# A convolution and gated feed-forward kernel: staging of the first group over DRAM, work reordered, SiLU in one operation

### What is the reference?

```python
def _L0_cond_ref(x, c, weight, c_weight, bias):
    out = lax.conv_general_dilated(x, weight, window_strides=(1,), padding=[(4, 4)],
                                   dimension_numbers=('NCH', 'OIH', 'NCH'), feature_group_count=4)
    ctx = jnp.einsum('nd,od->no', c, c_weight)
    return out + ctx[:, :, None] + bias[None, :, None]

def _L0_ffn_ref(x, W_gate, W_up, W_down):
    xt = x.reshape(-1, x.shape[-1])
    gate = jax.nn.silu(xt @ W_gate.T)
    y = gate * (xt @ W_up.T) @ W_down.T
    return y.reshape(x.shape[:-1] + (W_down.shape[0],))

x = x + _L0_ffn_ref(_L0_cond_ref(x, cond_128, fside_S_0, ...), W_gate, W_up, W_down)
```

### What was edited?

Group 0, staging: chunks 0 and 2 go as a whole to a DRAM tensor `turned` and come back turned, two DMAs for a chunk in place of eight; chunks 1 and 3 keep one DMA for a window, four of them now from ScalarE's queue. Bias: four one-column products at the start make a column of the bias, and ScalarE adds it when it copies the context out of the bank. Order: the weights' T's of block 1 come ahead of the operand sums, the reordering of the Toeplitz blocks stands between the two plain halves, and the parts of `K_S3` and `K_S4` move back. SiLU: one ScalarE operation in place of a sigmoid and a VectorE product, in all groups.

```diff
+        turned = nc.dram_tensor("turned", [2, JJ, R, CG, P], F32, kind="Internal").ap()
...
-        STAGED = JJ * LD
+        def staged_count(g, i):
+
+            return LD * (JJ * g + (JJ if i % 2 == 1 else 1))
...
+            def spill(i):
+
+                sp.wait_ge(conv_out, 2 * i + 3)
+                sp.dma_start(turned[i // 2].rearrange("w r o n -> (r o) w n"), windows(0, i)[:, :, :]).then_inc(spilled, LD)
+
+            def fetch(i):
+                sp.wait_ge(spilled, LD * (i // 2 + 1))
+                sp.dma_start(stage[:, i, :, :].rearrange("p o n -> p (o n)"), turned[i // 2].rearrange("w r o n -> (w r) (o n)")
+                             ).then_inc(staged[i], LD)
...
             load_nat(1)
-            for k in range(STEPS - 1):
-                stage_step(0, k)
+            spill(0)
+            stage_step(0, 2)
+            fetch(0)
+            stage_step(0, 3)
+            spill(2)
+            sp.wait_ge(conv_out, CPG - 1)
+            for w in range(2):
+                stage_window(sp, 0, KC - 1, w)
+            fetch(2)
             sp.wait_ge(conv_out, CPG)
-            for w in range(WB, JJ - 2):
+            for w in range(WB, WB + 2):
                 stage_window(sp, 0, KC - 1, w)
             load_nat(2)
...
                 for f in range(FC):
-                    if g == 0 and f + 2 < FC:
+                    if g == 0 and 0 < f < FC - 2:
                         wrap(f + 2)
                     if g == 0 and f + 1 < FC:
                         mix_t(f + 1)
+                        if f == 0:
+                            wrap(2)
                         mix_t_lo(f + 1)
...
                 pe.transpose(up_ps[:, 0:CH], ctx_w_nat, ident[0:CH, 0:CH])
-                pe.transpose(gate_ps[:, 0:P], cond_nat, ident[:]).then_inc(ctx_mm, 1)
+                pe.transpose(gate_ps[:, 0:P], cond_nat, ident[:])
+                pe.wait_ge(consts, 8)
+                for g in range(G):
+                    mm = pe.matmul(gate_ps[:, P + g:P + g + 1], bias_rep[:, g, :], ones[:, 0:1], start=True, stop=True, skip_group_check=True)
+                mm.then_inc(ctx_mm, 1)
...
             def ctx_products(groups):
                 pe.wait_ge(ctx_w_ready, 1)
                 pe.wait_ge(cond_ready, 1)
-                pe.wait_ge(consts, 8)
                 if groups[0] > 0:
                     pe.wait_ge(t_lo_done, 1)
                 for g in groups:
-                    to = ctx_bank(g)[:, g * P:(g + 1) * P]
-                    pe.matmul(to, ctx_w_rep[:, g, :, :], cond_t, start=True, stop=False)
-                    mm = pe.matmul(to, bias_rep[:, g, :], ones, start=False, stop=True)
+                    mm = pe.matmul(ctx_bank(g)[:, g * P:(g + 1) * P], ctx_w_rep[:, g, :, :], cond_t, start=True, stop=True)
                 mm.then_inc(ctx_mm, 1)
...
-                pe.wait_ge(g_done[1], 1)
+                pe.wait_ge(ctx_done, 2)
                 for grp in range(1, G):
-                    to = conv_ps if grp == G - 1 else xt_ps
-                    at = (grp - 1) % 2 * QN * CG
-                    mm = pe.matmul(to[:, at:at + QN * CG], reorder[:], toep[:, grp, :, :], start=True, stop=True)
+                    at, q = (grp - 1) * QN * CG, min(QN, TOK // CG - (grp - 1) * QN)
+                    mm = pe.matmul(xt_ps[:, at:at + q * CG], reorder[:], toep[:, grp, 0:q, :], start=True, stop=True)
+                    if q < QN:
+                        mm = pe.matmul(setup_a[:, 0:(QN - q) * CG], reorder[:], toep[:, grp, q:QN, :], start=True, stop=True)
                 mm.then_inc(toep_mm, 1)
...
                     elif f == 1:
-                        pe.wait_ge(ctx_done, 2)
+                        pe.wait_ge(toep_done, 3)
...
             def first_half():
                 pe.wait_ge(t_lo_done, 1)
+                pe.wait_ge(w_made[RAW_A1], 1)
+                plain(RAW_A1, RAW_A1, second_ps, True, parts=(0,))
+                ctx_products(range(1, G))
+                plain(RAW_A1, RAW_A1, second_ps, True, parts=(1,))
                 pe.wait_ge(conv_out, CPG)
-                pe.wait_ge(w_made[RAW_A1], 1)
-                plain(RAW_A1, RAW_A1, second_ps, True)
                 pe.wait_ge(w_made[K_S4], 1)
                 plain(RAW_A1, None, third_ps, True, product_done[5])
                 plain(RAW_B1, RAW_A1, chain_ps[0], True, product_done[0])
...
             turn_gate(1)
-            ctx_products(range(1, G))
+            turn_up(1)
             first_half()
-            turn_up(1)
+            reorder_toep()
             second_half()
             product(0, 1, 0)
             turn_gate(2)
...
-                    if g == 0 and k == 0:
-                        reorder_toep()
...
                 if grp == 1:
-                    act.wait_ge(toep_mm, 2)
-                    hi(toep[:, 1:G - 1, :, :], xt_ps[:, 0:(G - 2) * QN * CG].rearrange("p (g q o) -> p g q o", g=G - 2, o=CG))
-                    hi(toep[:, G - 1, :, :], conv_ps[:, 0:QN * CG].rearrange("p (q o) -> p q o", o=CG)).then_inc(toep_done, 1)
                     act.wait_ge(toep_done, 3)
                 hi(ta_hi[:], toep[:, grp:grp + 1, HALO:QN, :])
                 hi(tb_hi[:, TB0:P], toep[:, grp:grp + 1, 0:HALO, :]).then_inc(t_hi_done, 1)
+
+            def keep_toep():
+                act.wait_ge(toep_mm, 2)
+                q = TOK // CG - (G - 2) * QN
+                hi(toep[:, 1:G - 1, :, :], xt_ps[:, 0:(G - 2) * QN * CG].rearrange("p (g q o) -> p g q o", g=G - 2, o=CG))
+                hi(toep[:, G - 1, 0:q, :], xt_ps[:, (G - 2) * QN * CG:].rearrange("p (q o) -> p q o", o=CG))
+                hi(toep[:, G - 1, q:QN, :], setup_a[:, 0:(QN - q) * CG].rearrange("p (q o) -> p q o", o=CG)).then_inc(toep_done, 1)
...
-            def first_sigmoids():
+            def first_silus():
                 w = width(0)
                 act.wait_ge(product_done[2], 1)
-                act.activation(sig_a[0:w], second_ps[0:w, :], ACT.Sigmoid).then_inc(sig_a_done, 1)
+                act.activation(act_a[0:w], second_ps[0:w, :], ACT.Silu).then_inc(silu_a_done, 1)
                 act.wait_ge(product_done[1], 1)
-                act.activation(act_b[0:w], chain_ps[0][0:w, :], ACT.Sigmoid).then_inc(sig_b_done, 1)
+                act.activation(act_b[0:w], chain_ps[0][0:w, :], ACT.Silu).then_inc(silu_b_done, 1)
...
-            def sigmoid_a(n, f):
+            def silu_a(n, f):
                 act.wait_ge(gate_a_done, n)
                 w = width(f)
-                act.activation(sig_a[0:w], act_a[0:w], ACT.Sigmoid).then_inc(sig_a_done, 1)
-
-            def sigmoid_b(n, f):
+                act.activation(act_a[0:w], act_a[0:w], ACT.Silu).then_inc(silu_a_done, 1)
+
+            def silu_b(n, f):
                 act.wait_ge(product_done[5], n + 1)
                 act.wait_ge(g_done[1], n)
                 w = width(f)
-                act.activation(act_b[0:w], chain_ps[f % 2][0:w, :], ACT.Sigmoid).then_inc(sig_b_done, 1)
+                act.activation(act_b[0:w], chain_ps[f % 2][0:w, :], ACT.Silu).then_inc(silu_b_done, 1)
...
             def keep_ctx(n, groups):
                 act.wait_ge(ctx_mm, n + 1)
-                hi(ctxb[:, groups, :], ctx_bank(n - 1)[:].rearrange("p (g n) -> p g n", g=G)[:, groups, :]).then_inc(ctx_done, 1)
+                for g in groups:
+                    last = act.activation(ctxb[:, g, :], ctx_bank(g)[:, g * P:(g + 1) * P], ACT.Identity, bias=bias_col[:, g:g + 1])
+                last.then_inc(ctx_done, 1)
...
             act.wait_ge(ctx_mm, 1)
+            hi(bias_col, gate_ps[:, P:P + G])
             hi(cond_t, gate_ps[:, 0:P]).then_inc(cond_ready, 1)
             split_x(0, 1)
-            keep_ctx(1, slice(0, 1))
+            keep_ctx(1, (0,))
...
-            act.wait_ge(conv_out, CPG)
-            for w in range(JJ - 2, JJ):
-                stage_window(act, 0, KC - 1, w)
+            for step in range(2):
+                act.wait_ge(conv_out, CPG - 1 + step)
+                for w in range(WB * step + 2, WB * step + 4):
+                    stage_window(act, 0, KC - 1, w)
             prepare(1, 0)
-            keep_ctx(2, slice(1, G))
-            split_h(0, K_S3, 0)
-            split_h(0, K_S3, 1)
-            for q in range(2):
-                split_h(0, RAW_A2, q)
-                split_h(0, RAW_B2, q)
             prepare(1, 1)
+            keep_ctx(2, range(1, G))
+            split_h(0, RAW_A2, 0)
+            split_h(0, RAW_B2, 0)
+            split_h(0, RAW_A2, 1)
+            split_h(0, RAW_B2, 1)
+            prepare(1, 2)
+            keep_toep()
             for kind in (K_S1, K_S2):
                 split_h(0, kind, 0)
                 split_h(0, kind, 1)
-            first_sigmoids()
-            prepare(1, 2)
+            first_silus()
             prepare(1, 3)
+            split_h(0, K_S3, 0)
+            split_h(0, K_S3, 1)
             copy_chain(1, 1, 0)
...
                     copy_chain(n, f, 2)
-                    sigmoid_a(n, f)
```

(71 more changed lines are left out.)

### What does the profiler show before the change?

One profiled execution on the slowest core, in us unless ns is written; L12 is line 12 of the kernel. 1 busy time (PEld: TensorE's weight loads), 2 busy tenths in 40 slices (PEclk: granted clock), 3 DMA queues, 4 the chain that ended last, 5 costly groups with the idle time before them and its releaser, 6 DMA issues.

```text
span 750.7 us, 10175 instructions
## 1 busy us (share of the span) xinstructions
PE 738.9 (98%) x3375; PEld 602.0 (80%) x3375; DVE 437.6 (58%) x727; ACT 274.6 (37%) x521; POOL 51.4 (7%) x88
## 2 busy tenths in 40 slices
PE   7989999999999999999999999999999999999998
PEld 6767888878888888887888888887888888887886
DVE  4897877764765566547635656654753444445224
ACT  4565555543533333234422333324431322333221
POOL 4323223110000000000000000000000000000000
PEclk9999999999999999999999999999999999999999
DMA  6496677579987677665445976866443966665413
GB/s 187 123 309 213 212 267 267 179 242 323 347 276 252 211 222 209 207 205 168 163 128 172 283 202 197 243 194 181 157 138 104 312 190 197 193 194 170 141 29 113
DMA packets 115030, 152.38 MB, mean 203 GB/s; under 512 B 12482, under 2 KB 50530, under 8 KB 114978
## 3 DMA queue, kind: packets, MB, share of 16 engines
q1 hardware_dynamic: 114496, 151.51, 64.2%
q10 hardware_dynamic: 482, 0.21, 0.1%
HBM read 108.95 MB, written 34.34 MB: 191 GB/s over the span
## 4 chain that ended last, share of the span: by engine, by line
PE 94%; DVE 2%; DMA 1%; SPq 1%; ACT 1%; issue 1%; DVEq 0%
PE bank L729 55%; PE bank L792 32%; PE bank L647 3%; PE bank L642 3%; DVE hc_lo L1093 1%; SPq L346 1%; PE bank L685 1%; DMA x_in<-in_x 1%; PE bank L656 1%; PE bank L608 0%; PE bank L667 0%; DMA stage<-g_all 0%; DVE g_all L1309 0%; DVE g_all L1194 0%; DVE ring L1093 0%
## 5 line engine op out<-in xcount | busy, mean ns | idle before, releaser
L729 PE MATMUL bank<-hc_hi,ring 128*128 128x512 f32 (+1 forms) x1204 | 374.0, 392 | 1.4 <-issue 1.4
L729 PEld LDWEIGHTS bank<-hc_hi,ring 128*128 128x128 f32 (+1 forms) x1204 | 221.4, 185 | 50.8 <-issue 1.8
L729 PE MATMUL bank<-hc_lo,ring 128*128 128x512 f32 (+1 forms) x602 | 234.8, 390 | 0.0
L792 PE MATMUL bank<-ring,g_hi 128*128 128x512 f32 (+1 forms) x704 | 218.5, 392 | 0.0
L792 PEld LDWEIGHTS bank<-ring,g_hi 128*128 128x128 f32 (+1 forms) x704 | 131.2, 188 | 27.9 <-DVE g_lo L1093 0.8
L861 ACT ACTIVATE mix<-bank 128x512 f32<-128x512 f32 (+1 forms) x129 | 76.7, 594 | 183.1 <-PE bank L729 182.7
L792 PE MATMUL bank<-ring,g_lo 128*128 128x512 f32 (+1 forms) x352 | 137.1, 390 | 0.0
L729 PEld LDWEIGHTS bank<-hc_lo,ring 128*128 128x128 f32 (+1 forms) x602 | 111.5, 185 | 25.7
L1093 DVE TENSOR_TENSOR g_lo<-g_all,g_hi 128x512 fp32r<-128x512 f32 (+1 forms) x88 | 60.3, 688 | 84.4 <-ACT g_hi L861 84.4
L861 ACT ACTIVATE g_hi<-g_all 128x512 fp32r<-128x512 f32 (+1 forms) x88 | 55.1, 629 | 114.1 <-PE bank L792 114.0
L1275 DVE TENSOR_TENSOR mix<-bank,mix 128x512 f32<-128x512 f32 (+1 forms) x43 | 29.7, 691 | 91.6 <-ACT mix L983 91.6
(11 more groups left out here) (144 smaller groups left out, 510.2 us busy)
## 6 DMA issues: line engine op xcount, KB each, us to landing
ring<-saved SPq DMA_DIRECT2D x319, 256.0 KB, 3.0
saved<-ring SPq DMA_DIRECT2D x99, 256.0 KB, 3.8
g_all<-in_x SPq DMA_DIRECT2D x32, 256.0 KB, 3.5
out_y<-g_all SPq DMA_DIRECT2D x32, 256.0 KB, 3.5
x_in<-in_x SPq DMA_DIRECT2D x96, 64.0 KB, 2.1
stage<-win SPq DMA_DIRECT2D x96, 64.0 KB, 2.9
w_nat<-in_L_ffn_W_gate SPq DMA_DIRECT2D x10, 256.0 KB, 3.8
w_nat<-in_L_ffn_W_up SPq DMA_DIRECT2D x10, 256.0 KB, 4.0
```

The lines of the kernel that those rows point to most:

```text
L729: mm = pe.matmul(bank[0:w, :], wt, hv, start=fresh and q == 0 and t == 0, stop=q == 1 and t == 2, skip_group_check=not fresh)
L792: mm = pe.matmul(acc(half, tt)[:], gs, wd, start=f == 0 and t == 0, stop=f == FC - 1 and t == 2)
```

### What were the times without the change?

| | before |
|---|---|
| time, median of 3 runs | 754.35 us (753.17 to 754.47) |
| profiled execution | 752.54 us |
| its span | 750.7 us |
| TensorE matmul busy | 738.9 us (98%) |
| VectorE busy | 437.6 us (58%) |
| ScalarE busy | 274.6 us (37%) |
| GpSimd busy | 51.4 us (7%) |
| DMA packets | 115030, 152.38 MB |
| chain that ended last | PE 94%, DVE 2%, DMA 1%, SPq 1%, ACT 1%, issue 1% |

### What was predicted before the run?

After 100 us TensorE was taken to bound the kernel, so only changes before 60 us could count. The terms 1.9 + 1.2 + 0.2 + 0.7 = 4.0 us took 754.35 to 750.4 us, range 748.0 to 753.0.

### Did it help?

The kernel needs nearly the same time, 0.14% less.

| | before | changed |
|---|---|---|
| time, median of 20 runs each | 753.2 us (751.93 to 754.48) | 752.3 us (751.13 to 753.91) |
| ratio, 95% interval | | 0.9986 (0.9980 to 0.9993) |
| profiled execution | 752.54 us | 751.34 us |
| its span | 750.7 us | 749.5 us |
| TensorE matmul busy | 738.9 us | 737.7 us |

By the ratio the change gains 0.0014 x 753.2 = 1.05 us (the two medians are 0.9 us apart), about a quarter of the 4.0 us that were forecast. VectorE lost 58 us of work, and nearly none of that came back as time.

What follows compares the result with a forecast made beforehand.

Steps and rivals of the forecast that it cites:

- Staging over DRAM hides the queue's time and costs 0: Window copies occupy the queue 10.98 us; two chunks over DRAM should arrive about when the second half wants them: 0.
- The way to slower that was named: Chunks 2 and 3 land late, TensorE idles some 6 us before the second half: about 756.4 us; slower given 0.06.
- The reordering of the Toeplitz blocks no longer waits for the second gated product: Before 60 us: moved between the plain halves, the reordering waits for nothing late, saving TensorE's wait of 1.9 us.
- Three bias products leave the path: Before 60 us: each bias product holds TensorE 0.41 us; three leaving the path gain 1.2 us.
- Group 0's bias and its replacement: Group 0's bias product goes, four one-column products and an extra ScalarE copy come in: 0.2 us net gain.
- The unnamed wait at 57 us: TensorE's 1.4 us wait for ScalarE's copy of the chain behind the T's; half counted as gained, 0.7 us.
- SiLU brings nothing after 100 us: After 100 us 43 products leave each of two VectorE lines, but neither engine is waited for: no gain there.

### Why the prediction came out as it did

Faster was forecast, and faster it was, and 752.3 us lies inside the range of 748.0 to 753.0 us. The size did not hold: 4.0 us were forecast and by the ratio 1.05 us came, 752.3 us beside 753.2. The change was given a chance of 0.82 to be faster by over 0.2%; it is faster by 0.14% (0.07% to 0.20%), which had been given 0.12. That the time fell inside the range is luck: the forecast started from 754.35 us, the median of three runs, and the kernel before took 753.2 us over twenty. A gain of 1.05 us from 754.35 would have been 753.3 us, outside it.

The main cause of the measured outcome: in the first group the time is set by the landing of the last conv chunk in operand form and by the work behind it. Once that chunk is there, the changed kernel needs 28.18 us to the turn of gate block 4, where the kernel before needed 31.19: 3.0 us gained. But staging two chunks over DRAM made it land later, 9.90 us after the end of the convolution's matmuls instead of 8.14: 1.76 us given back. The difference, 1.25 us, is what the profiled stretch shows, and the measured gain is 1.05 us. With one copy for each window in place of the DRAM staging and all else as changed, the chunk landed after 8.05 us and the kernel took 749.81 us beside 752.88, a ratio of 0.9958 where the change has 0.9986: by these ratios the staging costs about 2.1 us.

Where the 3.0 us behind the landing come from: VectorE works with hardly a gap (busy 98 to 99%) from the chunk's low part to the T's of the next block. This took 18.80 us before (37.42 to 56.22) and takes 14.32 us now (38.95 to 53.27). Among what left it are the products that SiLU removes, the two low parts of `K_S4` (1.28 us) and the T's of block 1, which now come before the landing. ScalarE gives 1.0 us of this back, as it makes the high parts of `K_S4` between the T's and the copy that TensorE waits for, and TensorE's way from there to the turn is 0.4 us longer.

- *Staging over DRAM hides the queue's time and costs 0.* This is the step that failed first of all. The queue was indeed free earlier (the last window copy started at 32.04, not 34.00 us). But the write and the read of chunk 0 in series brought it at 26.9 us, at least 2.5 us later than before (its high part started at 24.46), which put the last conv result 1.5 us later against the end of the matmuls; and the last window flew 6.22 us instead of 2.73, because the 512 KB read of chunk 2 had been issued ahead of it. With chunk 0 alone put back to one copy for each window, the first delay vanished and the flight stayed 6.62 us (time 750.86 us beside 753.08); with the loads behind the windows held back until the chunk had landed, it stayed 6.19 us. The way to slower that was named, chunk 2 and chunk 3 landing late, is this mechanism for chunk 3, at 1.76 us instead of some 6.
- *The reordering of the Toeplitz blocks no longer waits for the second gated product: 1.9 us.* That wait is gone. But it was not the order alone. With SiLU alone put into the kernel before, this wait fell from 1.9 to 1.0 us and the unnamed one from 1.4 to 1.0, and the stretch behind the landing took 29.85 us in place of 31.19. So the order of the work accounts for 3.0 - 1.3 = 1.7 us of the shorter stretch, by subtraction; the new order without SiLU was not run.
- *Three bias products leave the path: 1.2 us.* The work left, the time did not: TensorE came early to the second quarter of the first plain product and stood there 1.41 us for the low part. With the three bias products put back, the kernel took 751.68 us beside 753.08, ratio 0.9984, against 0.9986 without them. The term was TensorE's busy time, read as time of the path.
- *Group 0's bias and its replacement: 0.2 us net.* The end of the convolution's matmuls stood 0.23 us earlier in the profiled execution, but the same moment differs by 0.95 us between the profiles of the kernel before and of that kernel with SiLU alone, whose TensorE work is alike up to there, so this neither holds nor falls.
- *The unnamed wait at 57 us, for ScalarE's copy of the chain behind the T's, halves: 0.7 us.* What it waits for was read rightly; that it halves was not. 1.4 became 1.1 + 0.2 us. Counted from the end of the convolution's matmuls, the copy let TensorE go 1.7 us earlier, but TensorE also came 1.4 us earlier (some 2.8 had been forecast), so nearly all of the wait stayed. All kernels with the new order show 1.1 us of it unless a late store holds ScalarE up, also the one where chunk 3 came 1.85 us sooner. It ends where VectorE's work behind the landing ends, and TensorE's arriving earlier cannot shorten the way.
- *SiLU brings nothing after 100 us.* Right: VectorE had 54 us less to do there and TensorE's fill did not change. Before 56 us it was undercounted: SiLU alone took 751.82 us beside 753.08, ratio 0.9978.

### What carries over to other kernels?

Before adding up the work that a change takes from an engine, find the event from which the stretch keeps a constant length over variants (here the landing of one chunk: 28.17 to 28.20 us behind it in four kernels with the new order and 28.41 in a fifth); only what moves that event, or shortens the way behind it, is worth time. A detour over DRAM that saves issues in a queue has to be costed by the landing of the last small copy behind it, not by the queue's own time. When a wait vanishes, add up all waits of the stretch: 3.3 us before and 3.4 us after say at once that they have only moved.

### What did the runs show of the hardware?

Each figure here is from a profiled execution.

TensorE starts at half rate. In the kernel before, 128x512 matmuls of the first conv step start 0.43 us apart until about 14 us, then 0.23 us apart; the windows view gives the granted clock as 1.00, the level of 2.4 GHz, both from 12 to 14 us, with 6 matmuls, and from 14 to 16 us, with 12. So here the distance of the starts shows it and the clock column does not:

```profile
12.39 0.63 PE L642 MATMUL bank<-hc_hi,ta_lo 128*128 128x512 f32 x1
12.82 0.63 PE L642 MATMUL bank<-hc_lo,ta_hi 128*128 128x512 f32 x1
...
15.20 0.39 PE L642 MATMUL bank<-hc_lo,ta_hi 128*128 128x512 f32 x1
15.43 0.40 PE L647 MATMUL bank<-hc_hi,tb_hi 128*128 128x512 f32 x1
```

```profile
12.00:14.00 2.00, 2.00 (x6) 1.61 (x6) 0.69 (x1) 0.60 (x1) 1.09 (x1) 1.00 0.46 162
14.00:16.00 2.00, 2.00 (x12) 1.63 (x12) 1.13 (x2) 0.60 (x1) 0.97 (x1) 1.00 0.00 0
```

The moment of the step varies between executions: about 12.5 us in the changed kernel, 12.0 with the windows put back, 14.4 with the bias put back, and about 16 with SiLU alone, whose TensorE work equals the kernel before's up to there. The start of the transposes after the convolution lies between 28.15 and 29.57 us in the eight profiles, later the later the step is. Whether this makes up the spread of 2.5 us over the 20 runs is not shown, since only the profiled executions have a timeline. The Trainium skill, page "TensorE: Matmul & The Clock Gate", section "Wait — 56ns, not 53.3ns?", gives 426.7 ns start to start for 512 columns at 1.2 GHz, which agrees with the 0.43 us, and 215.7 ns at 2.4 GHz, against 0.23 us here; the measured ones count.

A VectorE operation with two SBUF inputs, 128x512, takes 0.68 us alone and 1.00 to 1.68 us beside a GpSimd sum of two SBUF inputs (1.23 us at 27.60 in the changed kernel, with GpSimd busy from 26.98 to 29.98). The Trainium skill, "GPSIMD Engine Reference", section "8. Key points", says that GpSimd shares its SBUF interfaces with VectorE and names contention with VectorE instructions that have two SBUF inputs; the traces agree.

The last window copy of 64 KB flies 2.4 to 2.7 us at the end of a row of its like (three traces), and 6.2 to 6.6 us with a 512 KB read issued ahead of it (four traces). The SiLU in place takes ScalarE the same 0.62 us as the sigmoid did, and there is one table load in each of the two kernels, at the start.
